# Node layer and stored edge layer in the first pass, centred layer norms, degrees moved ahead of the rows

**Profiler page.** How to read it: one execution, slowest core, us unless ns; L and a number is a source line. 1 busy time by engine, 2 the same in 40 slices (tenths; PEclk the granted TensorE clock), 3 DMA queues, 4 the chain that set the end, 5 groups by cost and what they waited for, 6 DMA issues and landing times. The chain is left out here.

```text
span 2288.9 us, 52728 instructions
## 1 busy us (share of the span) xinstructions
PE 1976.7 (86%) x14240; PEld 1725.3 (75%) x14240; DVE 1593.9 (70%) x6424; ACT 910.2 (40%) x2552; POOL 1365.2 (60%) x1485
## 2 busy tenths in 40 slices
PE   8799999999999299999993878887875799999997
PEld 4477887877778277777772877877775799998897
DVE  8734666656566799999994555656654577777766
ACT  6422333323333066666663112111211355555555
POOL 6676777767620033333335777777773777777772
PEclk9978999999999599999996899899997899999999
DMA  2345776767654167777774777777774789899996
GB/s 63 98 118 141 173 165 157 163 151 166 146 140 122 48 200 205 205 204 205 204 205 107 168 180 180 179 180 178 177 180 103 187 217 222 216 222 217 219 217 149
DMA packets 567279, 387.81 MB, mean 169 GB/s; under 512 B 365041, under 2 KB 512649, under 8 KB 567006
## 3 DMA queue, kind: packets, MB, share of 16 engines
q1 hardware_dynamic: 356908, 224.37, 38.4%
q0 software_dynamic: 53440, 101.51, 19.3%
q10 hardware_dynamic: 156658, 58.70, 9.8%
HBM read 248.79 MB, written 135.55 MB: 168 GB/s over the span
## 5 line engine op out<-in xcount | busy, mean ns | idle before, releaser
L1185 POOL DMA_INDIRECT l_g_rows<-z,ends_i x784 | 746.1, 952 | 276.6 <-issue 238.5
L1264 DVE TENSOR_SCALAR l_hot<-iota_i,l_win 96x128 f32<-96x128 int32 x1568 | 334.1, 299 | 324.7 <-DMA l_win<-rows 318.4
L1351 PE MATMUL bank<-ident,z_res 128*96 128x128 f32 x1568 | 332.5, 295 | 174.2 <-DVE l_hot L1264 173.3
L585 POOL DMA_INDIRECT msg<-in_x,ends_i x392 | 371.7, 948 | 125.1 <-issue 119.2
L1351 PEld LDWEIGHTS bank<-ident,z_res 128*96 128x96 f32 x1568 | 225.8, 175 | 196.8 <-DVE l_hot L1264 144.9
L1352 PE MATMUL bank<-l_hot,l_win 97*96 97x128 f32 x1568 | 320.2, 287 | 0.0
L1353 PE MATMUL bank<-l_hot,l_win 96*96 96x128 f32 x1568 | 320.1, 287 | 0.0
L949 POOL DMA_DIRECT2D x<-l_x_rows x98 | 73.6, 751 | 371.0 <-ACT l_x_rows L1116 371.0
L1406 ACT ACTIVATE z_res<-bank,dinv 128x96 f32<-128x96 f32 x392 | 101.3, 341 | 424.7 <-PE bank L1362 406.3
L1352 PEld LDWEIGHTS bank<-l_hot,l_win 97*96 97x96 f32 x1568 | 232.2, 176 | 0.0
L1353 PEld LDWEIGHTS bank<-l_hot,l_win 96*96 96x96 f32 x1568 | 230.9, 175 | 0.0
(11 more groups left out here) (213 smaller groups left out, 4070.1 us busy)
## 6 DMA issues: line engine op xcount, KB each, us to landing
l_win<-rows SPq DMA_DIRECT2D x1176, 73.5 KB, 2.0
rows<-l_g_rows SPq DMA_DIRECT2D x196, 192.0 KB, 3.3
x_win<-in_x SPq DMA_DIRECT2D x294, 72.0 KB
rows<-msg ACTq DMA_DIRECT2D x49, 392.0 KB
xc<-in_xT SPq DMA_DIRECT2D x98, 192.0 KB
l_xc<-in_xT SPq DMA_DIRECT2D x98, 192.0 KB, 2.8
x<-l_x_rows POOLq DMA_DIRECT2D x98, 192.0 KB, 3.0
z<-z_res POOLq DMA_DIRECT2D x98, 192.0 KB, 3.5
```

Of the source, the lines that this page charges most:

```text
L585: nc.gpsimd.indirect_dma_start(msg[:, c, 0:C], None, a["x"], bass.IndirectOffsetOnAxis(ends_i[:, 0, c:c + 1], axis=0)).then_inc(gathered[g ...
L1185: nc.gpsimd.indirect_dma_start(g_rows[:, h % GS, u, :], None, z_of, bass.IndirectOffsetOnAxis(ends_i[:, 0, c:c + 1], axis=0)).then_inc(gat ...
L1264: V.tensor_scalar(hot[0:XP, h % 2, u * XW + w, :], iota_i[0:XP, :], float((h * HALF + u) * P), win[0:XP, s, u, w, DST:DST + 1], ALU.add, A ...
L1351: T.matmul(to, z_res[:, h * HALF + u, :], ident[:], start=True, stop=False)
```

**Starting point.**

| what | value |
|---|---|
| time, median of 3 runs | 2313.55 us |
| the profiled execution's own time, span | 2290.82 us, 2288.9 us |
| TensorE matmul, busy | 1976.7 us (86%) |
| weight load, busy | 1725.3 us (75%) |
| VectorE, busy | 1593.9 us (70%) |
| ScalarE, busy | 910.2 us (40%) |
| GpSimd, busy | 1365.2 us (60%) |
| moved by DMA | 387.81 MB, mean 169 GB/s |

**Computes.**

```python
def _mlp(h, W, b, gamma, beta):
    h = relu(h @ W + b)
    mu = mean(h, axis=0); var = mean(square(h - mu), axis=0)
    return gamma * (h - mu) * rsqrt(var + 1e-5) + beta

# L0
node_feat = _mlp(x, W_node, b_node, g_node, beta_node)
edge_feat = _mlp(edge_attr, W_edge, b_edge, g_edge, beta_edge)      # edge_attr has 4 columns
message = _mlp(concatenate([x[src], x[dst], edge_feat], axis=1), W_msg, b_msg, g_msg, beta_msg)
x = _layernorm(x + segment_sum(message, dst) + node_feat)           # over the 96 channels

# L1, with self-loops added to src and dst
def gcn_conv(x, W, b):
    deg = segment_sum(1, dst); norm = rsqrt(deg)[src] * rsqrt(deg)[dst]
    return segment_sum((x @ W)[src] * norm[:, None], dst) + b
h = prelu(gcn_conv(x, W1, b1), a); h = prelu(gcn_conv(h, W2, b2), a)
return _layernorm(x + h)
```

**Patch.** The first pass now also loads x, computes the node layer and its statistics, and writes the relu of the edge layer to a table in HBM; the message pass reads that table back instead of computing the edge layer, and has no node layer. The copy of the x[dst] columns moves from VectorE to ScalarE, with two sets of columns. `LEAD` is 14 instead of 7. Both layer norms get rows that are already centred (the weights that produce them are multiplied by I - 1/C), so that no mean is subtracted. In the first layer one of four variances is a Square with a sum on ScalarE, the degree is multiplied into the variance ahead of the one square root, and the two z rows that VectorE scaled are scaled by ScalarE. In the second convolution the variance is one multiplication with a sum per tile.

```diff
-LEAD = 7
+LEAD = 14
+    feat_tab = nc.dram_tensor("feat", [2 * groups, C, COLS], F32, kind="Internal").ap()
...
+                step(V.tensor_copy(ident_w1[:, 0:C], centre[:]))
...
# first pass: VectorE
                 def edge_stats(s, it):
                     dve.wait_ge(e_relu[s], it + 1)
+                    V.bn_stats(st_e[...], h4[s % SLOTS]).then_inc(e_stat[s], 1)
+                    dve.wait_ge(n_relu[s], it + 1)
+                    V.bn_stats(st_n[...], h_node[s % 2]).then_inc(n_stat[s], 1)
# first pass: queue of SyncE
+                    sp.dma_start(feat_tab[bass.ds(half, 1), :, :].rearrange("o c e -> (o c) e"), h4[s % SLOTS]).then_inc(e_out[s], 16)
...
+                    sp.dma_start(ea[k:k + 5, :], a["eaT"][:, bass.ds(at, COLS)]).then_inc(ea_in[s], 16)
+                    sp.dma_start(xc[0:C, s % SLOTS, :], a["xT"][0:C, bass.ds(at, COLS)]).then_inc(xc_in[s], 16)
+                    if later(it) or s >= 3:
+                        features_out(*before(s, it, 3))
# first pass: TensorE and ScalarE
+                    T.matmul(ps_n[s % 2][0:C, :], w_node[:], xc[:, s % SLOTS, :], start=True, stop=True).then_inc(n_layer[s], 1)
+                    nc.scalar.activation(h_node[s % 2], ps_n[s % 2][0:C, :], ACT.Relu).then_inc(n_relu[s], 1)
# message pass
-                                T.matmul(ps_e[k][0:C, :], w_edge[32 * (s + k):32 * (s + k) + 5, :], ea[32 * (s + k):32 * (s + k) + 5, 0, :],
-                                         start=True, stop=True).then_inc(e_layer[k], 1)
-                        T.matmul(ps_n[0:C, :], w_node[:], xc[:, q, :], start=True, stop=True).then_inc(n_layer[q], 1)
-                    V.bn_stats(st[...], h[:]).then_inc(n_stat[i % 2], 1)
-                    V.tensor_copy(g_cols[:, 1, :], ps_d[0:C, :]).then_inc(dst_cols[i % 2], 1)
-                        nc.scalar.activation(feat[0:C, :], ps_e[q][0:C, :], ACT.Relu).then_inc(feat_set[q], 1)
-                        nc.scalar.activation(h[:], ps_n[0:C, :], ACT.Relu).then_inc(n_relu[q], 1)
+                    sp.dma_start(xc[0:C, s, :], feat_tab[bass.ds(half, 1), :, :].rearrange("o c e -> (o c) e")).then_inc(feat_in[s], 16)
+                        nc.scalar.copy(g_cols[:, q, 1, :], ps_d[0:C, :]).then_inc(dst_cols[q], 1)
# first layer: VectorE
-            V.reciprocal(inv[:, s], dev[:, s]).then_inc(rstd_set, 1)
-            V.reciprocal(dinv[:, four], sqs[:, four]).then_inc(dinv_set, 1)
-            V.tensor_tensor(to_x[:, s], inv[:, s], sqs[:, four], ALU.mult).then_inc(scales, 1)
-            V.tensor_tensor(to_z[:, s], inv[:, s], dinv[:, four], ALU.mult).then_inc(scales, 1)
-            V.scalar_tensor_tensor(lift[:, s], mv[:, s, :, 0], -1.0, to_x[:, s], ALU.mult, ALU.mult).then_inc(lifted, 1)
-                V.tensor_scalar(z_res[:, h * HALF + u, :], of_tile(h, u)[:, C:2 * C], to_z[:, h % 2, u:u + 1], None, ALU.mult).then_inc(z_high, 1)
+            V.reciprocal(to_z[:, s], dev[:, s]).then_inc(to_z_set, 1)
+            V.tensor_tensor(to_x[:, s], to_z[:, s], sqs[:, four], ALU.mult).then_inc(to_x_set, 1)
+            V.scalar_tensor_tensor(dev[:, s], mv[:, s, :, 1], EPS, sqs[:, h * HALF:(h + 1) * HALF], ALU.add, ALU.mult).then_inc(var_deg, 1)
# first layer: ScalarE
+            nc.scalar.activation(squares[:], of_tile(h, HALF - 1)[:, 0:C], ACT.Square, scale=C ** -0.5, accum_out=mv[:, s, HALF - 1, 1:2]).then_inc(own_var, 1)
+            for u in range(HALF):
+                nc.scalar.activation(z_res[:, h * HALF + u, :], of_tile(h, u)[:, C:2 * C], ACT.Copy, scale=to_z[:, s, u:u + 1]).then_inc(z_set, 1)
+                nc.scalar.activation(x_rows[:, h % OS, u], of_tile(h, u)[:, 0:C], ACT.Copy, scale=to_x[:, s, u:u + 1]).then_inc(x_set, 1)
# second convolution
+                V.scalar_tensor_tensor(squares[:, u % 2], y[:, s, u], 1.0 / C, y[:, s, u], ALU.mult, ALU.mult, accum_out=var[:, s, u:u + 1]).then_inc(var_set, 1)
+                T.matmul(to, part[:, s, 0, u * P:(u + 1) * P], plus[:], start=True, stop=False)
```

More of the change, by code:

```diff
@@ L129, in build_program @@
             g_dst = sb1("g_dst", [P, 2, NEAR, C])
[L130 to L137, removed]
+            g_far = g_dst[:].rearrange("p s u c -> p (s u) c")
+            g_cols = sb1("g_cols", [C, 2, 2, COLS])
+            ea = sb1("ea", [P, COLS])
+            xc = sb1("xc", [C + 1, SLOTS, COLS])
+            h4 = [g_cols[:, i // 2, i % 2, :] for i in range(SLOTS)]
+            st_e = sb1("st_e", [C, 2 * groups, 6])
             ones = sb1("ones", [P, P])
@@ L143, in build_program @@
             shifts = sb1("shifts", [C, C + 2])
+            h_node = [x_win[:, i].rearrange("p u w c -> p (u w c)")[:, 0:COLS] for i in range(2)]
             firsts = dinv[:]
@@ L149, in build_program @@
             far_i = sb1("far_i", [1, 1], I32)
-            mst = sb1("mst", [P, C, 6])
+            mst_st = sb1("mst_st", [P, max(C, 2 * groups), 6])
+            mst, st_n = mst_st[:, 0:C, :], mst_st[0:C, 0:2 * groups, :]
             blk = sb1("blk", [P, BLOCKS, 2, C])
@@ L164, in build_program @@
             w_edge = sb1("w_edge", [P, C])
-            w_src = sb1("w_src", [C, C])
-            w_dst = sb1("w_dst", [C, C])
-            w_ef = sb1("w_ef", [C + 1, C])
+            w_src, w_dst, w_raw = (sqs[0:C, i * C:(i + 1) * C] for i in range(3))
+            w_ef = sqs[0:C + 1, 3 * C:4 * C]
             b_msg = sb1("b_msg", [1, C])
@@ L196, in build_program @@
                          (firsts_i, a["dst"][0:1, :].to_broadcast([P, chunks]))]
[L197 to L198 removed]
+            first_loads += [(w_node[0:C, :], a["W_node"]), (w_node[C:C + 1, :], a["b_node"])]
+            loads = [(w_src, a["W_msg"][0:C, :]), (w_dst, a["W_msg"][C:2 * C, :]),
                      (w_ef[0:C, :], a["W_msg"][2 * C:3 * C, :]), (b_msg[:], a["b_msg"]),
@@ L223, in edge_sums, with before @@
                     step(h_ % SLOTS, h_ // SLOTS)
+            def before(s, it, steps_back):
+                q = s - steps_back
+                return q % (2 * SLOTS), it + q // (2 * SLOTS)
             def ago(s, it, steps_back):
@@ L454, in _ @@
                 step(V.memset(m_one, 1.0 / n))
[L455 to L458, removed]
                 end = full - (BLOCKS - 1) * IN_BLOCK * HALF
@@ L507, in _, with features_out, layers_in @@
                     sp.dma_start(to, of).then_inc(edges_in, 16)
-                def edge_stats(s, it):
+                def features_out(s, it):
+                    half = it * (2 * SLOTS) + s
+                    if not peeled(it):
+                        half = sp.snap(half)
+                    sp.wait_ge(e_relu[s], it + 1)
+                    if not peeled(it):
+                        sp.sem_inc(sp_passed, 1)
+                    sp.dma_start(feat_tab[bass.ds(half, 1), :, :].rearrange("o c e -> (o c) e"), h4[s % SLOTS]).then_inc(e_out[s], 16)
+                def layers_in(s, it):
                     at = it * (2 * SLOTS * COLS) + s * COLS
@@ L519, in edge_stats @@
                             sp.dma_start(to, of).then_inc(nodes_in, 16)
-                prepass(sp, edge_stats)
+                prepass(sp, layers_in)
+                for h_ in range(halves - 3, halves):
+                    features_out(h_ % (2 * SLOTS), h_ // (2 * SLOTS))
                 sp.wait_ge(edges_in, 16 * len(end_loads))
[L523 to L540, removed]
+                for s in range(2 * SLOTS):
+                    sp.wait_ge(n_layer[s], in_all(s))
+                    sp.wait_ge(n_stat[s], in_all(s))
+                sp.wait_ge(steps, when["en_stats"])
+                for s in range(2 * SLOTS):
+                    sp.wait_ge(e_out[s], 16 * in_all(s))
                 def messages(s, it):
@@ L544, in messages @@
                     q = s % 2
-                    at = it * (SLOTS * COLS) + s * COLS
                     skip = near(s) * P
-                    more = at + skip
+                    more = it * (SLOTS * COLS) + s * COLS + skip
                     if not peeled(it):
-                        at, more = sp.snap(at), sp.snap(more)
-                    lows = [sp.value_load(ends_i[0:1, 1, bass.ds(it * (SLOTS * HALF) + s * HALF + u, 1)], min_val=0, max_val=n_pad - 1)
-                            for u in range(near(s), HALF)]
+                        more = sp.snap(more)
+                    half = it * SLOTS + s
+                    if not peeled(it):
+                        half = sp.snap(half)
+                    lows = values_of_row(nc, ends_i[0:1, 1, bass.ds(it * (SLOTS * HALF) + s * HALF, HALF)], n_pad - 1)[near(s):]
                     if there(last_one):
@@ L554, in messages @@
                     sp.dma_start(dst_i[:, skip:], a["dst_row"][:, bass.ds(more, COLS - skip)].to_broadcast([XP, COLS - skip])).then_inc(dst_in[q], 16)
[L555 to L558, removed]
+                    if later(it):
+                        sp.wait_ge(pre[q], nth((s, it - 1)))
                         if not peeled(it):
                             sp.sem_inc(sp_passed, 1)
```

(125 more changed lines are left out.)

177 lines of the change are left out of this document (78 added, 99 removed).

**After the run.** The edit cost 11.3% of the run time.

The kernel with the change took 2535.44 us (median of 4 runs, 2528.62 to 2542.29) against 2296.8 us before (median of 4 runs, 2274.62 to 2347.55): ratio 1.113, 95% interval 1.106 to 1.120, slower. The forecast was 2310 us.

The account below looks back on a forecast made before the run. It took GpSimd's gathers to bound most of the message pass and TensorE the first layer. Terms: 2313 + 41 (first two passes) - 40 (first layer) - 3 (second convolution), about 2310 us; range 2245 to 2385 us.

Parts of the forecast that it names:

- a gain and a loss of 40 us each: Whole kernel: about 41 us lost by the end of the message pass, 40 us won in the first layer.
- The first pass: First pass: 2.0 us per half instead of 0.7, from matmuls and traffic, ending near 215 us instead of 85.
- The transfers: First pass: held by transfers at 2.7 us per half, another 70 us, 2380 us; slower by over 2% had chance 0.26.
- The message pass: After the first pass: ends at 785 us against 741, about 41 us lost after the shorter tail.
- GpSimd's pace: Message pass: gathers of 1.25 us, ten per pair of half groups, 12.5 us a pair; 33 groups take 412 us.
- The last 14 groups: End of the message pass: messages already gathered, TensorE needs about 10 us a pair, 140 us in all.
- The first groups: Start of the message pass: 18 us, between the first pass's end near 215 us and 233 us.
- The first layer: First layer: VectorE falls from 4.4 to 3.7 us per half, TensorE then limits at about 4.0; 40 us won.
- The second convolution: Second convolution: 192 gathers in 240 us set its time; the lighter norm is off its path, gaining 0 to 3 us.

**Why the prediction was wrong.**

The forecast was 2310 us, a gain and a loss of 40 us each; measured were 2535 us, 11% over the kernel before. All numbers below are device time on one core; a half is 512 nodes or edges, and there are 98.

The main cause: in the first pass TensorE runs the edge matmul (5 rows) and the node matmul (97 rows) of each half one after the other at 1.2 GHz, 1.95 us each, for all 98 halves. The pass ends at 394 us, and ended at 81 us before. With the edge matmul replaced by a repeat of the node matmul, same columns, same transfers, the clock rose to 2.4 GHz after 6 us, a half took 1.8 us, the pass ended at 200 us and the kernel took 2334 us (one run). So the slow matmuls cost 194 us of the pass and 201 us of the kernel, more than four fifths of the 239 us by which it became slower.

Not all of the 194 us is the clock. At the low clock a 97-row matmul behind another took 1.71 us, and 1.95 us in turn with one of 5 rows. An estimate from these two: 98 x 2 x 0.24 = 47 us go with the turns, and the other 147 us with the clock.

Point by point:

- **The first pass, forecast at 2.0 us per half, 215 us in all.** This step failed: it measured 3.9 us and 394 us. The term was put together from two matmuls "near 1.7 us" for both, priced by the node matmul in the first layer, 592 ns per instruction, and from transfers as the limit. In the first pass the same instruction (two make a fp32 matmul) took 1115 ns. The price came from a stage where TensorE was at the high clock and was used in a stage where it wasn't. The kernel before had the evidence: its own first pass showed edge matmuls of 1096 ns an instruction, and a node matmul at its 91st us took 1.92 us, one at its 98th 1.02 us. The forecast used none of the three.
- **What hid the low clock before.** The edge matmuls use 5 rows each, in four different groups of 32 rows. In the kernel before they stood side by side and ran about three at a time: 180 instructions of 1096 ns in 63 us. With a 97-row node matmul between every two of them nothing overlaps. Issued in fours again, with the node matmuls behind them, the pass fell to 308 us and the kernel to 2455 us (one run); a part of that came from a clock that rose now and then, to a mean of 0.64. The Trainium skill ("TensorE: Matmul & The Clock Gate", Part 3, "The mechanism") says that matmuls in different row groups overlap; both traces agree (three at a time before, and two 5-row matmuls in 1.15 us in the run with the edge matmuls in fours, where one 97-row matmul took 1.02).
- **The transfers, which the forecast feared most** (70 us more as the way to the slow side). They weren't the limit. The slow side came by another way than the one named: the kernel moved 96 to 143 GB/s in the pass, and with both matmuls cut to 32 columns the same loads and stores reached 276 GB/s and the pass ended at 194 us. Nor was it the number or the length of the matmuls: cut into pieces of 128 columns they took the same time (2542 us for the kernel). With the edge matmul alone cut to 32 columns a half took 2.40 us and the kernel 2397 us: most of one of the two serial matmuls was gone, and the node matmul still took 1.95 us.
- **The message pass, forecast at 570 us from the end of the first pass to its own end.** It measured 628 us, a mis-sized term of 58 us in three parts. GpSimd's pace was right: 66 halves in 420 us, 12.7 us a pair against 12.5, 8 us more. The last 14 groups, which need no more gathers of messages, were to take 5 us per half, and took 5.9 (27 halves in 162 us): VectorE waited 55 us there for the load of the next dst row, which is issued only when the last one-hot rows are built, and TensorE's clock was granted at 0.88. That is 22 us more. The first groups, for which the forecast had 18 us, took 46 us (394 to 440 us), 28 us more, all of it at the low clock: the rise came at 440.5 us. This is read from the trace; no run took it apart.
- **The first layer, forecast at 4.0 us per half.** It measured 4.00, and 4.38 before: right. With the new norms alone, and both earlier passes as they were, the kernel took 2277 us, 1.5% under the kernel before (ratio 0.985, interval 0.978 to 0.992).
- **The second convolution, forecast to gain 0 to 3 us.** From the end of the first layer to the end of the kernel it was 1063 us before and 1065 us after.

The sum of the forecast with the two measured terms in place: 2310 + (394 - 215) + 58 = 2547 us, against 2535 measured.

That the clock and the turns between 5 and 97 rows are the cause is shown by the swap. What kept the clock low is shown only in this sense: with a repeat of the node matmul in place of the edge matmul it rose. The swap changed the rows, the weights and the moving tile together, and no run took them apart. Nor do the 5-row matmuls explain all of it: in the kernel with the change TensorE was busy 29.9 of the 30.5 us from 410 to 440.5 us with matmuls of 96 to 128 rows alone, and the clock was still low. With the edge matmul cut to 32 of its 512 columns it was low until 287 us as well.

**To carry to other kernels.**

A matmul's price holds only at the clock of the stage where it was read: before work is moved into another stage, look up the duration of the matmuls that run there now. A stage that looks cheap because small matmuls overlap in separate rows stops being so when a full-height matmul is put between them; keep them in a run (80 us here). And a stage that moves to TensorE's limit gives nothing back from faster transfers or lighter statistics: with TensorE busy 180 of 180 us, VectorE stood idle two thirds of the time.

**What the chip showed that was not expected.**

- TensorE stayed at the low clock for 380 us of matmuls back to back with no idle time in front of any, and for 48 us more behind them, the first 17 of these with idle gaps: 3.9 us per half with 5-row and 97-row matmuls in turn, 1.8 us with 97 rows in both.
- The granted clock of the profile read 1.00 over that whole stretch, and also in the first 85 us of the kernel before, where a matmul took twice its later time. The traces hold no clock record before the first rise (at 440.5 and at 93.2 us), and the column shows that as 1.00. The durations of one and the same matmul are the safer sign.
- At the low clock a node matmul took 1.71 us from start to start behind another node matmul, and 1.95 us in turn with 5-row matmuls, the same 512 columns in both.
- A matmul over 5 rows started the next one 1.95 us later, as one over 97 rows did, and cutting each into four pieces with four times the weight loads changed its time by nothing that was seen (156.0 us against 156.9 us for the same columns).
